# A graph kernel on one core: the second layer's edges gather 512-byte rows in target order, and the basis products follow the sum

### What does this kernel compute?

```python
a = w_comp[etypes]                       # (edges, 8)
z = x[src]
msg = a[:, 0:1] * (z @ weight[0])
for b in range(1, 8):
    msg = msg + a[:, b:b+1] * (z @ weight[b])
msg = msg * norm                          # one number per edge
agg = segment_sum(msg, dst)
out = relu(agg + h_bias + x @ loop_weight)
```

### Which lines change?

Part by part, in the order of the program:

- Constants and `middle`: the coefficients are made for the 784 tiles in target order (49 steps instead of 52). The relation and the weight are taken from the slots as they lie, so the transposes and the choosing of fields are gone; relations take one ScalarE copy. GpSimd does 312 of the 782 scatters here instead of 391, and `build_adjacency` 470 instead of 391.
- `edges1` makes two fewer loads; it keeps its tiles.
- `finish1_tables2` stores the normalised state itself, 512 KB per chunk of 8 windows, as the table of 512-byte rows; of the products only the one with the loop weight is left.
- `edges2` is new, on the pattern of `edges0`. Per pair VectorE makes a 128 by 256 tile (one-hot of 32 targets times 8 coefficients) and copies the gathered tile into a place of its own; TensorE does one matmul into one of two PSUM cells; per bucket ScalarE copies the cell out and clears it, and per window stores 512 KB to `sums2`.
- `finish2_table3` loads these sums back and does the 8 basis products per window (`mix`), which VectorE adds to `acc` (`add_sums`); the later steps of its pipe are moved one chunk or more back.
- `convolve`: TensorE does not wait for the roots and weights before the first strip; VectorE waits for the bias and the roots in two steps.

The diff, cut to its core:

```diff
-STEPS = TILES // BATCH_TILES
+STEPS = DT // BATCH_TILES
-BEFORE_COUNTS = EC // 2
+BEFORE_COUNTS = 2 * EC // 5
...
-            act.activation(slots[:, :, F_SRCT], slots[:, :, F_SRC].bitcast(I32), ACT.Copy).then_inc(q["source_floats"], 1)
-            act.wait_ge(q["taken"], 2 * FIELD_CHUNKS)
-            for h in range(2):
-                for n, part in ((1, src_of), (2, rel), (3, weights)):
-                    act.activation(part[:, h * HALF:(h + 1) * HALF], half_banks[h][n][:, 0:HALF], ACT.Copy).then_inc(q["half_taken"], 1)
-            act.wait_ge(q["half_taken"], 8)
-            act.nop().then_inc(q["rel_staged"], 1)
...
-            sp.wait_ge(q["half_taken"], 8)
-            sp.dma_start(D["pair_key"], key_of[:, :]).then_inc(q["pairs_out"], 16)
-            sp.dma_start(D["pair_src"].bitcast(I32), src_of[:, :]).then_inc(q["pairs_out"], 16)
...
-                                weights[:, n * BATCH_TILES:(n + 1) * BATCH_TILES].rearrange("p (h j) -> p h j", h=2).unsqueeze(3).to_broadcast(
+                                slots[:, n * BATCH_TILES:(n + 1) * BATCH_TILES, F_WEIGHT].rearrange("p (h j) -> p h j", h=2).unsqueeze(3).to_broadcast(
...
+            tab = D["tab2"].rearrange("(w p) c -> p w c", p=P)
+            for c, (w0, w1) in enumerate(CHUNKS):
+                sp.wait_ge(q["normed"], c + 1)
+                sp.dma_start(tab[:, w0:w1, :], hid[:, w0:w1, :]).then_inc(q["stored"], 16)
+            sp.wait_ge(q["stored"], 16 * LAST)
...
-                for c in range(2):
-                    pe.matmul(p_z[:, z, c, :], hT[:, z, :], wt[:, 4 * c:4 * c + 4, :].rearrange("p b h -> p (b h)"), start=True, stop=True)
-                pe.matmul(p_l[:, z, 0:H], hT[:, z, :], wl[:, :], start=True, stop=True).then_inc(q["product"], 1)
...
+            table_products(pe, q, lambda n, w: hid[:, w, :], hT, wl, p_t, p_l, K["ident"], lambda n: pe.wait_ge(q["normed"], n // 2 + 1))
...
+            def out(n):
+                w0, w1 = FOURS[n]
+                v.wait_ge(q["product"], n + 1)
+                v.tensor_tensor(acc[:, w0:w1, :], p_l[:, n % 2, 0:P * (w1 - w0)].rearrange("p (w h) -> p w h", h=H),
+                                bcast_mid(bias[:, :], w1 - w0), ALU.add).then_inc(q["out"], 1)
...
+def edges2(nc, D, K):
+    HOTS, STAGES, WIDE = 4, 3, BASES * SUB
+        rows, own = s.sb("rows", [P, R0 * G, H]), s.sb("own", [P, HOTS, G, H])
+        hot = s.sb("hot", [P, HOTS, G, WIDE])
+        coef = s.sb("coef", [P, DT, BASES])
+        numbers = s.sb("numbers", [P, BUCKETS, SUB])
+        empty = s.sb("empty", [P, WIDE])
+        sums = s.sb("sums", [P, STAGES, BASES, P])
+        cells = s.ps("cells", [P, 2, 512])
+        q = {n: s.sem(n) for n in ("loaded", "numbered", "emptied", "tiles_in", "freed", "hot", "copied", "product", "taken", "cleared")}
+        stored = [s.sem(f"stored{z}") for z in range(STAGES)]
+        gathered = [K["pool_sems"].pop() for _ in range(R0)]
+        slots, regs = K["slots"], K["regs"]
+        def load_registers(engine, row, first, count, most):
+            _, values = nc.values_load_multi_w_load_instructions(
+                regs[row:row + 1, first:first + count], engines=[engine], min_val=0, max_val=most,
+                skip_runtime_bounds_check_because="the chip bounds the tiles and buckets as it works them out")
+            return list(values)
+            def tile_in(g, slot, turn):
+                sp.wait_ge(gathered[slot], 16 * G * (turn + 1))
+                sp.sem_inc(q["tiles_in"], 1)
+            def tile_out(g, slot, turn):
+                at = slice(g, g + 1) if isinstance(g, int) else ds(g, 1)
+                pairs = sp.value_load(regs[REG_SP:REG_SP + 1, at], min_val=1, max_val=VG)
+                sp.wait_ge(q["copied"], pairs)
+                sp.sem_inc(q["freed"], 1)
+            for_groups(sp, [(0, tile_in), (LAG0, tile_out)], R0, DG)
+            for z in range(STAGES):
+                sp.wait_ge(stored[z], 16 * len(range(z, HI, STAGES)))
+            for g in range(DG):
+                wait(pool, q["freed"], g - R0 + 1)
+                for j in range(G):
+                    pool.indirect_dma_start(out=rows[:, (g % R0) * G + j, :], out_offset=None, in_=D["tab2"][:, :],
+                                            in_offset=bass.IndirectOffsetOnAxis(ap=slots[:, G * g + j, F_SRC:F_SRC + 1].bitcast(I32), axis=0)).then_inc(gathered[g % R0], 16)
+        @block.vector
+        def _(v):
+            v.memset(empty[:, :], 0.0).then_inc(q["emptied"], 1)
+            by_iota = numbers[:, :, :].rearrange("p b d -> p (b d)").rearrange("p (n c) -> p n c", c=BUCKETS)
+            for n in range(SUB):
+                o = v.tensor_scalar(by_iota[:, n, :], K["iota"][:, 0:BUCKETS], float(n * BUCKETS), None, ALU.add)
+            o.then_inc(q["numbered"], 1)
+            v.wait_ge(q["numbered"], 1)
+            v.wait_ge(q["loaded"], 16)
+            tile_and_bucket = {}
+            def tiles_of(g):
+                return [(w >> 8).with_bounds(min_val=0, max_val=DT - 1) for w in tile_and_bucket[g]]
+            def hots(g, slot):
+                words = tile_and_bucket[g] = load_registers(mybir.EngineType.DVE, REG_DVE, G * g, G, DT * 256 - 1)
+                wait(v, q["product"], G * (g - HOTS + 1))
+                for j, tile in enumerate(tiles_of(g)):
+                    bucket = (words[j] & 255).with_bounds(min_val=0, max_val=BUCKETS - 1)
+                    o = v.scalar_tensor_tensor(hot[:, slot, j, :].rearrange("p (b d) -> p b d", d=SUB),
+                                               numbers[:, ds(bucket, 1), :].to_broadcast([P, BASES, SUB]), slots[:, ds(tile, 1), F_KEY],
+                                               coef[:, ds(tile, 1), :].rearrange("p a b -> p (a b)").unsqueeze(2).to_broadcast([P, BASES, SUB]),
+                                               ALU.is_equal, ALU.mult)
+                o.then_inc(q["hot"], 1)
+            def copies(g, slot):
+                groups = v.value_load(regs[REG_SP:REG_SP + 1, DG + g:DG + g + 1], min_val=1, max_val=DG)
+                v.wait_ge(q["tiles_in"], groups)
+                for j, tile in enumerate(tiles_of(g)):
+                    place = (tile & (R0 * G - 1)).with_bounds(min_val=0, max_val=R0 * G - 1)
+                    o = v.tensor_copy(own[:, slot, j, :], flat(rows[:, ds(place, 1), :]))
+                o.then_inc(q["copied"], 1)
+                tile_and_bucket.pop(g)
+            each_group([(0, hots), (0, copies)], VG, HOTS)
+        @block.tensor
+        def _(pe):
+            for g in range(VG):
+                buckets = load_registers(mybir.EngineType.PE, REG_PE, 2 * G * g + G, G, BUCKETS - 1)
+                for j in range(G):
+                    half = (buckets[j] & 1).with_bounds(min_val=0, max_val=1)
+                    if j % 2 == 0:
+                        k = (G * g + j) // 2
+                        ready = pe.value_load(regs[REG_SP:REG_SP + 1, ALLOWED + k:ALLOWED + k + 1], min_val=1, max_val=REAL + 1)
+                        pe.wait_ge(q["cleared"], ready)
+                    if j == 0:
+                        pe.wait_ge(q["hot"], g + 1)
+                        pe.wait_ge(q["copied"], g + 1)
+                    pe.matmul(cells[:, ds(half, 1), 0:WIDE].rearrange("p a c -> p (a c)"), own[:, g % HOTS, j, :], hot[:, g % HOTS, j, :],
+                              start=False, stop=True, skip_group_check=True).then_inc(q["product"], 1)
+            act.wait_ge(q["emptied"], 1)
+            for z in range(2):
+                act.activation(cells[:, z, 0:WIDE], empty[:, :], ACT.Copy).then_inc(q["cleared"], 1)
+            for b in range(REAL):
+                w, part = b // TYPES, b % TYPES
+                pairs = act.value_load(regs[REG_PE:REG_PE + 1, ENDS + b:ENDS + b + 1], min_val=1, max_val=VT)
+                act.wait_ge(q["product"], pairs)
+                wait(act, stored[w % STAGES], 16 * (w // STAGES))
+                act.activation(sums[:, w % STAGES, :, part * SUB:(part + 1) * SUB], cells[:, b % 2, 0:WIDE].rearrange("p (b d) -> p b d", d=SUB),
+                               ACT.Copy).then_inc(q["taken"], 1)
+                act.wait_ge(q["taken"], b + 1)
+                act.activation(cells[:, b % 2, 0:WIDE], empty[:, :], ACT.Copy).then_inc(q["cleared"], 1)
+                if part == TYPES - 1:
+                    act.dma_start(D["sums2"][w, :, :], sums[:, w % STAGES, :, :].rearrange("p b n -> p (b n)")).then_inc(stored[w % STAGES], 16)
...
+            for w in range(HI):
+                wait(sp, q["mixed"], w - RING + 1)
+                sp.dma_start(sums[:, w % RING, :, :].rearrange("p b n -> p (b n)"), D["sums2"][w, :, :]).then_inc(arrived[w % RING], 16)
...
+            def mix(n):
+                w0, w1 = FOURS[n]
+                wait(pe, q["summed"], n - 1)
+                for w in range(w0, min(w1, HI)):
+                    pe.wait_ge(arrived[w % RING], 16 * (w // RING + 1))
+                    for b in range(BASES):
```

(56 more changed lines are left out.)

249 lines of the change are left out of this document (59 added, 190 removed).

### Where does the old version spend its time?

One profiled execution on the slowest core, in us unless ns is written; L12 is line 12 of the kernel. 1 busy time (PEld: TensorE's weight loads), 2 busy tenths in 40 slices (PEclk: granted clock), 3 DMA queues, 4 the chain that ended last, 5 costly groups with the idle time before them and its releaser, 6 DMA issues. The chain is left out here.

```text
span 7739.1 us, 133599 instructions
## 1 busy us (share of the span) xinstructions
PE 6070.4 (78%) x34928; PEld 4272.6 (55%) x34928; DVE 4467.4 (58%) x13848; ACT 3018.7 (39%) x8075; POOL 4040.9 (52%) x4041
## 2 busy tenths in 40 slices
PE   6757627789957288775666556899999699999999
PEld 4326416788833144333555444899999444444444
DVE  9987915566644799776666666788888400000000
ACT  0001103444502136776666664788888100000000
POOL 6777777777677777502777771677777000000000
PEclk9877869999969699998777787999999899999999
DMA  1003312222230135665222224999999488788787
GB/s 46 3 6 95 98 50 55 55 55 55 50 99 13 29 95 178 202 213 158 53 53 53 53 52 126 364 383 386 379 382 381 181 294 293 284 294 293 290 304 266
DMA packets 531654, 1300.21 MB, mean 168 GB/s; under 512 B 107301, under 2 KB 332697, under 8 KB 498442
## 3 DMA queue, kind: packets, MB, share of 16 engines
q0 software_dynamic: 221568, 548.08, 22.0%
q1 hardware_dynamic: 114942, 568.32, 20.6%
q10 hardware_dynamic: 194700, 178.41, 7.1%
HBM read 1066.26 MB, written 228.24 MB: 167 GB/s over the span
## 5 line engine op out<-in xcount | busy, mean ns | idle before, releaser
L1979 PE MATMUL edge_p_m<-edge_rows,edge_onehot 128*128 128x128 f32 x9984 | 1128.8, 276 | 42.1 <-ACT edge_rows L1911 36.9
L1979 PEld LDWEIGHTS edge_p_m<-edge_rows,edge_onehot 128*128 128x128 f32 x9984 | 1120.5, 192 | 50.3 <-issue 28.7
L201 POOL DMA_INDIRECT edge_rows<-tab,edge_slots x832 | 811.9, 976 | 635.8 <-DMA edge_slots<-slots_s 382.4
L201 POOL DMA_INDIRECT edge_rows<-tab,pairs_pair_src x832 | 838.9, 1008 | 490.8 <-issue 218.9
L2288 PE MATMUL conv_p_o<-conv_ring,acc_acc 128*128 128x512 f32 (+1 forms) x2548 | 1039.0, 569 | 31.6 <-DMA conv_roots<-dis_row 31.2
L1911 ACT ACTIVATE edge_rows<-edge_rows,edge_coef 128x128 f32<-128x128 f32 x3328 | 995.5, 387 | 168.7 <-DMA edge_rows<-tab,pairs_pair_src 168.7
L2169 PE MATMUL adj_cells<-adj_hot_joint,adj_hot_low 128*128 128x392 bf16 x3920 | 742.4, 332 | 354.0 <-SPq L2115 255.1
L208 POOL DMA_INDIRECT slots_s<-source_pays,source_row_s x782 | 842.9, 1078 | 286.7 <-issue 250.9
L577 POOL DMA_INDIRECT slots_d<-all_slots,pro_row_d x782 | 763.7, 977 | 295.0 <-issue 247.0
L982 POOL DMA_INDIRECT all_x<-tab_src,all_slots x784 | 744.3, 949 | 254.0 <-issue 238.8
L2288 PEld LDWEIGHTS conv_p_o<-conv_ring,acc_acc 128*128 128x128 f32 x2548 | 468.3, 191 | 585.0 <-issue 553.6
(11 more groups left out here) (457 smaller groups left out, 10041.3 us busy)
## 6 DMA issues: line engine op xcount, KB each, us to landing
conv_ring<-adjacency SPq DMA_DIRECT2D x252, 1792.0 KB, 7.1
adjacency<-adj_counts ACTq DMA_DIRECT2D x196, 784.0 KB
tab<-tab_o SPq DMA_DIRECT2D x50, 512.0 KB, 2.6
edge_rows<-tab,edge_slots POOLq DMA_INDIRECT x832, 2.6
edge_rows<-tab,pairs_pair_src POOLq DMA_INDIRECT x832, 5.9
tab_src<-all_x SPq DMA_DIRECT2D x50, 260.0 KB
tab_dst<-acc_acc SPq DMA_DIRECT2D x50, 260.0 KB
acc_acc<-tab_dst SPq DMA_DIRECT2D x50, 260.0 KB
```

What stands on the lines that cost most here:

```text
L201: pool.indirect_dma_start(out=rows[:, slot, j, :], out_offset=None, in_=table[:, :], in_offset=bass.IndirectOffsetOnAxis(ap=index, axis=0) ...
L1979: m = pe.matmul(at, onehot[:, z, j, :], rows[:, slot, j, b * H:(b + 1) * H], start=(n == 0), stop=(n == len(PARTS) - 1))
```

### How long did it take before?

| engine | busy us | share of the span | instructions |
|---|---|---|---|
| PE | 6070.4 | 78% | 34928 |
| PEld | 4272.6 | 55% | 34928 |
| DVE | 4467.4 | 58% | 13848 |
| ACT | 3018.7 | 39% | 8075 |
| POOL | 4040.9 | 52% | 4041 |

### What happened to the run time?

The kernel now needs 2.3% less time.

The changed kernel takes 7555.2 us (median of 4, 7550.1 to 7562.0), the kernel before took 7736.8 on the same occasions: a ratio of 0.9767, 95% interval 0.9755 to 0.9779. The forecast was 7500, with a range of 7455 to 7610. Direction and range held; 55 us of the forecast gain of some 235 did not come. The profiled execution spans 7560.2 us.

What follows compares the result with a forecast made beforehand. TensorE was taken to bound the second layer's edges, POOL the layer-0 edges and the new edge stage. Terms -62.4 - 79.4 - 160.2 + 88.3 - 20.9 = -234.6 gave 7506.4 profiled, 7500 as median; range 7455 to 7610.

Steps and rivals of the forecast that it cites:

- Bound of the kernel now, and stages that add: Whole kernel: stages do not overlap, so gains sum; TensorE bounds the second layer's old edges, POOL the layer-0 edges.
- `middle`, -62.4: Middle stage: earlier relations, three fewer coefficient steps and 79 scatters moved away save 62.4 us; bounds -50 to -65.
- the 52.0 promised: Middle stage: one ScalarE copy makes the relation fields, so their first use starts 52.0 us earlier.
- Tables, -79.4: Second layer's tables: without basis products 150.4 us becomes 71.0, measured by the similar pipe before the convolutions.
- Edges, -160.2: Second layer's edges: bound by POOL's 784 gathers at 1.265 us, 1168.6 us becomes 1008.4; VectorE's 745 hidden.
- Waits and register loads of a group, shared by 4: 0.12: Second layer's edges: VectorE's waits and register loads cost 0.12 us of its 0.76 us per pair.
- the rival's: Second layer's edges: open register loads make VectorE the bound at 1.11 us a pair, whole kernel at 7608 us; 13%.
- the forecast's own signs: New edges: right if gathers pace 1.25 to 1.28 us and pairs cost under 1.0; wrong if gathers await freed places.
- The tail of 16 us: Second layer's edges: after the last gather, landing, VectorE groups, last product, ScalarE, store and meeting take 16 us.
- GpSimd slowed by the copies, a rival: Second layer's edges: VectorE's f32 copies lock the shared port, gathers take 1.494 us, whole kernel at 7680 us; 4%.
- Before the convolutions, +88.3: Stage before the convolutions: 784 added TensorE records plus stalls of 6.7, 7.9, 7.9 us raise 62.0 to 150.3 us.
- Convolutions, -20.9: Convolutions: the first matmul no longer waits for the roots but for the adjacency's first piece, saving 20.9 us.

Runs made afterwards that it cites:

- e5_order: Changed kernel with SyncE issuing the two stores of relation rows ahead of ten weight loads in the middle stage: 7549.9 us, stage 457.9.
- e3_counts: Changed kernel with the scatters split 391 and 391 again, as in the kernel before: 7607.5 us, middle stage 515.6.
- e9_arith: Changed kernel with VectorE working out a group's tile count in registers instead of loading it: 7508.6 us, second layer's edges 1022.5.
- e4_split: Changed kernel with each 128x256 instruction L1848 split into two of 128x128: 7641.4 us, second layer's edges 1154.6.
- e7_nohot: Changed kernel without the two-input instructions L1848 after the first four groups, copies and register loads kept: 7479.3 us, second layer's edges 995.4.
- e2_lag8: Changed kernel with turns and products 8 instead of 6 steps behind the basis products before the convolutions: 7516.9 us, that stage 121.9.
- e10_after: The changed kernel unaltered, run once more beside a version with three edits combined: 7556.5 us (7547.3 to 7561.6).
- e8_ahead: Changed kernel with VectorE's register loads issued right behind the four L1848 instead of ahead: 7544.7 us, second layer's edges 1060.6.
- e6_all: Changed kernel with tile count in registers, lag of 8 and relation-row stores first, all together: 7486.5 us (median of 5).

### Why was the prediction right or wrong, by its steps?

- **Bound of the kernel now, and stages that add.** Right: edits in one stage left the others alone, and the gains of three edits added, 70 of 71 us by the medians.
- **`middle`, -62.4.** Came as -54.6 in the profiled run and as -59 to -65 in the others; right in size. One thing was missed inside: the relation rows are first used 4.6 us later than the 52.0 promised. Their stores stand behind ten loads in SyncE's queue, and moving them ahead brought 3.4 of it back (`e5_order`). The claim that the moved scatters carry this gain is shown by `e3_counts`, and the stage ends as forecast, with GpSimd's drain done at 2530 and SyncE at 2580.
- **Tables, -79.4.** Right to 1 us, since the stage that served as the measure has the same steps.
- **Edges, -160.2.** Wrong by 53 us, and this is where the forecast failed. The mis-sized term is "Waits and register loads of a group, shared by 4: 0.12", a pair: it is at least 0.35 (1.39 us a group). With L1848 at 0.418 and the copy at 0.21, near the forecast's 0.415 and 0.22, the pair costs 0.97 and not 0.76. The measured price lies between the forecast's and the rival's, which put 0.35 on top of the 0.12 (1.11 a pair). The remark that it "could bite at the end alone" was right; but the rival was priced over all 980 pairs on average (1088 us), with its limit at an average of 1.01 us a pair, and the forecast set the average of 745 us against 992. Where a tile has 1.48 pairs the limit is 1.28/1.48 = 0.86 us a pair. Compared stretch by stretch, 0.97 x 1.48 = 1.44 us a tile against 1.28 in the last eighth, the tail and the waits follow. By the forecast's own signs the pace of 1.28 and the price under 1.0 stood for it, the latter by a hair, and the five waits for freed places were the sign it had named against itself. `e9_arith`, `e4_split` and `e7_nohot` show it from three sides. Of the 53 us, 11.5 are waits for places and 30.5 the tail; the other 11 are the pace, 1.28 taken as 1.265. The tail of 16 us itself was sized rightly: it is 15.6 and 15.8 where VectorE keeps up (`e9_arith`, `e7_nohot`). The forecast's own range, 7468 to 7535, was missed; the whole range held because it reached up to this rival's 7608, and not because the term held.
- **GpSimd slowed by the copies, a rival.** Fell: 980 copies leave the gathers at 1.250 (`e7_nohot`). What slows them is L1848, the instruction with two inputs, by 0.03 us a gather on average; that was inside the bounds and named nowhere. Cut into two instructions of 128x128 it slows them less, to 0.964 us busy a gather (755.7/784, `e4_split`) instead of 0.978. The forecast's row for a price, the scatters at 1.494 us in the adjacency stage, stood beside bf16 instructions (L2152, L2153) and not beside f32 copies, so it bore less on the question than the text gave it. Of this the Trainium skill ("SBUF — State Buffer", section "SBUF: two separate sides") says two things. That an f32 copy from SBUF to SBUF on VectorE locks GpSimd out of writing descriptors: no run here shows such a price. That VectorE contends for the shared ports with two SBUF inputs as well, against a GpSimd instruction that reads SBUF: the traces agree in sign, 24 us over 784 gathers, but no run separates the second input from the other properties of L1848.
- **Before the convolutions, +88.3.** Right to 1 us, and `e2_lag8` shows that the stalls hang on the lag and on VectorE's steps for the chunk just summed, as it was read. Part of the closeness is luck: the forecast's 7.9 us had two additions and ended with ScalarE's copy, the 7.7 measured have one addition (0.69) in them and end with the first of VectorE's two table rows (0.64 each), which the chain as forecast did not hold.
- **Convolutions, -20.9.** Right (-19.0, and -24.6 in `e10_after`): TensorE starts 8.4 us into the stage, when the first piece lands, where it started after 29.

```profile
5934.69 1.22 PE L2254 MATMUL conv_p_o<-conv_ring,acc_acc 128*128 128x512 f32 x1 [10.68 <-DMA conv_ring<-adjacency]
```

### What carries over to other kernels?

When two engines share a stage at different units (tiles here, pairs there), compare them in each stretch of the data and not by their totals: with a ring of 32 tiles between them, an engine with 5% slack by its lowest price (951 us of work against 1003) cost 42 us at the end. The limit in a stretch is the other engine's pace divided by the pairs a tile has there, 0.86 us a pair at the end here and not the 1.01 of the average. Price the loads of registers on the engine that needs them; a value that can be computed from one already loaded can save a load, here 0.85 us a group of four pairs. And in a pipe over chunks, the lag between two users of one in-order queue is a constant to be checked against the chain behind it: raising it by two steps gave 29 us.

### What was not expected of the hardware?

A load of registers on VectorE has no fixed price. In this stage one word took 0.54 us and four words 0.57, and neither was hidden by the engine's running instructions beyond the last one (`e8_ahead`). With the load of one word gone, the load of four words took 0.34 in the same stage (`e9_arith`, and `e6_all` too), as it does in layer 0's stage, where VectorE has one such load a group. Other engines load one word in this stage in 0.27 (SyncE), 0.28 (ScalarE) and 0.31 us (TensorE). The Trainium skill ("DMA: Bandwidth & Descriptors", section "Latency and other measured facts") gives a floor of some 600 ns for such a load. The larger ones come near it; those of 0.27 to 0.34 lie below, and here the measurement decides. No run tells why, with two loads a group, the one of four words cost VectorE more.

And a gather of 128 rows takes 0.946 us beside f32 copies alone (`e7_nohot`), as it does in layer 0's stage (0.947), and 0.978 beside the 128x256 instructions with two SBUF inputs.
